# A two-stage kernel: waits in another order, a load without waits, unused matmuls, and an end in two ways

## The chip, the cores and the metric

The kernel runs on one core of one Trainium2 chip, as one program. The metric is the device time of one execution in microseconds (us). The core has five engines with a queue of instructions each: TensorE (PE; PEld is its weight load), VectorE (DVE), ScalarE (ACT), GpSimd (POOL) and SyncE (SP), which here only issues transfers (DMAs). The queues wait for one another by semaphores.

## What is computed

Cross attention, and then a mixture of eight experts with two picks for each token, both with a residual. Shapes: 32 x 128 tokens of 256, context of 192, 16 heads of 64, hidden size 1024.

```python
def _L0_xattn_ref(x, context, Wq, Wk, Wv, Wo, bo):
    q = (x @ Wq).reshape(B, Nq, h, dh)
    k = (context @ Wk).reshape(B, Nk, h, dh)
    v = (context @ Wv).reshape(B, Nk, h, dh)
    scores = jnp.einsum('bqhd,bkhd->bhqk', q, k) * scale
    attn = jax.nn.softmax(scores, axis=-1)
    out = jnp.einsum('bhqk,bkhd->bqhd', attn, v).reshape(B, Nq, h * dh)
    return out @ Wo + bo
...
def _L0_ffn_ref(x, Wg, bg, W1, b1, W2, b2, gamma, beta):
    logits = jnp.einsum('btd,de->bte', x, Wg) + bg
    top2_vals, top2_idx = jax.lax.top_k(logits, 2)
    scores = jax.nn.softmax(top2_vals, axis=-1)
    combine = jnp.einsum('btk,btke->bte', scores, jax.nn.one_hot(top2_idx, E))
    h = jax.nn.gelu(jnp.einsum('btd,edh->bteh', x, W1) + b1[None, None], approximate=False)
    y = jnp.einsum('bteh,ehd->bted', h, W2) + b2[None, None]
    out = jnp.einsum('bted,bte->btd', y, combine)
    return _layer_norm(x + out, gamma, beta)
...
x = x + _L0_xattn_ref(_layernorm(x), ctx_768, ...)
x = x + _L0_ffn_ref(_layernorm(x), ...)
```

## The kernel before

The order of every engine's work is written out by hand: each engine has one program for each of two stages, and a barrier of all engines stands between the stages.

**Attention** (`attention`) takes the 32 batches in eight groups (`NG`) of four. A group's norm, projections, scores, softmax, values and output projection run in eight steps `m`, pipelined over the engines. Its routing follows one group later: TensorE turns the normed tokens `z` over (`transpose_routed`), multiplies by the gate's weights (`gate`), VectorE picks two experts (`routing_picks`), TensorE counts ranks (`rank`), VectorE makes places (`routing_places`), and POOL scatters each token's row to its expert's region in DRAM (`routed_in`), eight scatters a group. In the same stage POOL splits the experts' weights in two halves (hi and lo) and SyncE stores them to `w_split`. The last group has nothing behind it: its routing stands alone at the end of the stage. There TensorE also counts the tokens of each expert (`counted`, into a part of `s_ps`), VectorE works out tables (which region and which expert each of the 71 tiles has), SyncE and ScalarE pad the regions (`pad`, four transfers each), and SyncE loads the first two tiles (`tile`).

SyncE's program at the end of the stage is, in this order: load expert 0's biases and weights (`Ring.load`: two biases, then eight halves of weights, each behind a wait for all that came before); store the last group's tokens to `sum_dram` (the residual of the second part); four pads; store of `x2` plus beta to `out`; seven waits; the loads of the first two tiles. The code at the seven waits is quoted in the diff below.

**Experts** (`experts`) take 71 tiles of 128 rows, one behind another. TensorE multiplies by hi and lo halves in three products, ScalarE and VectorE do bias, gelu and the split, and POOL adds the 128 result rows into `sum_dram` with an indirect accumulating DMA (L1275). SyncE loads expert `e` when expert `e - 2` is done.

**The end** (in `experts`): SyncE loads eight groups of `x2` (`x2_all`) beside the last experts, and, when the last rows are added, eight groups of sums (`sum_all`). VectorE takes statistics of four groups (`bn_stats`, `bn_aggr`) and their inverse roots (`rsqrt_and_shift`), twice (`TAIL`); ScalarE scales and shifts each group (L1357), VectorE multiplies it by gamma (L1428) and adds `x2` (L1431), and SyncE stores it to `out` (L1257), which held `x2` plus beta until then. `ADDED`, which is 0, is the number of groups that are not to be added by VectorE.

Of the kernel before, what the change touches and what calls it, by code (L numbers as in the profile page):

```python
# [27 lines left out]
P = 128  # L28
# [23 lines left out]
TAIL = (4, 4)  # L52
ADDED = 0
TAIL_TILES = max(TAIL) * GB
# [123 lines left out]
class Ring:  # L178
# [8 lines left out]

    def load(self, eng, e):

# [5 lines left out]
        for n, to in enumerate((self.w1_hi, self.w1_lo, self.w2_hi, self.w2_lo)):  # L195
            for half in range(2):
                eng.wait_ge(self.came, done)
                cols = slice(half * (WIDE // 2), half * (WIDE // 2) + WIDE // 2)
                at = slice(r * WIDE + cols.start, r * WIDE + cols.stop)
                eng.dma_start(to[:, at].bitcast(F32), self.w_split[4 * e + n, :, cols]).then_inc(self.came, 16)  # L200
                done += 16
# [53 lines left out]
def attention(nc, x, ctx_in, Wq, Wk, Wv, Wo, bo, Wg, bg, beta, out, sum_dram, routed_in,  # L255
              W1, W2, w_split, ident, cells, weights, tables, tile, tile_in):
    with ExitStack() as ctx:
# [130 lines left out]
        def _(sp):  # L388
# [45 lines left out]
            def turn(g, more=True):  # L434
# [22 lines left out]
                if last:  # L457
                    drained(sp, g, ("q5", 0), ("k5", 0), ("v5", 0))
                    for half in piece_stored:
                        sp.wait_ge(half, (NG - 1) * (PIECES // 2) * 32)  # L460
                    weights.load(sp, 0)
                if not last:
# [34 lines left out]
            store_x2(NG - 1)  # L497
            sp.wait_ge(x2_stored, 16 * NG)
            sp.wait_ge(z_stored, 16 * NG)
            sp.wait_ge(padded, 16 * (E + 2))  # L500
            for half in piece_stored:
                sp.wait_ge(half, NG * (PIECES // 2) * 32)
            sp.wait_ge(tables_ready, 1)
            sp.wait_ge(scattered, 16 * 2 * GB * NG)
            for s in range(2):
                row = sp.value_load(tables.x_row[0:1, bass.ds(s, 1)], min_val=0, max_val=E * REGION)
                sp.dma_start(tile[:, s, :], routed_in[bass.ds(row, P), :]).then_inc(tile_in[s], 16)

        @block.gpsimd
# [473 lines left out]
        def _(pe):  # L983
# [136 lines left out]
            def rank(g):  # L1120
# [6 lines left out]
                i.then_inc(full[b], 1)  # L1127

            def turn(g):
                for m in range(NM):  # L1130
# [47 lines left out]
            project_out(NG, 1, False)  # L1178
            project_out(NG, 2, False)
            transpose_routed(NG)  # L1180
            gate(NG)
            rank(NG)

            pe.wait_ge(x2_ready, 2 * NG)
            mm(n_ps, ones_b[:, :], chosen_sum[:, :], start=True, stop=True).then_inc(counted, 1)


# [3 lines left out]
def experts(nc, routed_in, ident, cells, weights, tables, tile, tile_in, sum_dram, gamma, out):  # L1191
    with ExitStack() as ctx:
# [34 lines left out]
        sum_in = [sem(f"sum{g}_in") for g in range(NG)]  # L1227
        chain, norm_ready, normed = sem("norm_chain"), sem("norms_ready"), sem("normed")

        block = ctx.enter_context(nc.Block())  # L1230
# [30 lines left out]
        def _(pool):  # L1261
# [39 lines left out]
            step(SLOTS - 2, 1)  # L1301
            step(SLOTS - 1, 0)

        @block.scalar
# [56 lines left out]
        def _(dve):  # L1361
# [48 lines left out]

            def scale(i):

                first, count = sum(TAIL[:i]), TAIL[i]
                for n in range(count):
                    dve.wait_ge(sum_in[first + n], 16)
                    for b in range(GB):
                        last = nc.vector.bn_stats(stats[:, n * GB + b, :], sum_all[:, first + n, b, :])  # L1417
                link(last)
                for b in range(count * GB):
                    last = nc.vector.bn_aggr(mv[:, b, :], stats[:, b, :])  # L1420
# [5 lines left out]
            def finish(g):  # L1426
                dve.wait_ge(normed, g + 1)
                scale_by_gamma = nc.vector.tensor_tensor(sum_all[:, g, :, :], sum_all[:, g, :, :],  # L1428
                                                         gamma_all[:, :].unsqueeze(1).to_broadcast([P, GB, D]), ALU.mult)
                link(scale_by_gamma)  # L1430
                nc.vector.tensor_tensor(sum_all[:, g, :, :], sum_all[:, g, :, :], x2_all[:, g - ADDED, :, :], ALU.add).then_inc(finished, 1)  # L1431

            dve.wait_ge(params_in, 16)
            dve.wait_ge(x2_in, 16 * (NG - ADDED))
            scale(0)
            for i in range(1, len(TAIL)):
                scale(i)
                for g in range(sum(TAIL[:i - 1]), sum(TAIL[:i])):
                    finish(g)
            for g in range(NG - TAIL[-1], NG):  # L1440
                finish(g)
# [106 lines left out]
```

## Time and profile before

| | us |
|---|---|
| median of 3 runs (lowest to highest) | 1169.35 (1168.04 to 1172.87) |
| the profiled execution, own time | 1171.5 |
| its span, first to last instruction | 1169.7 |
| TensorE busy | 1054.1 (90%) |
| VectorE busy | 683.5 (58%) |
| POOL busy | 604.8 (52%) |
| ScalarE busy | 585.9 (50%) |

All rows come from the profiled execution, whose time lies 1.8 us above its span and 2.15 us above the median. Times in rows are us from the span's start. Busy shares are means over stages with different limits, so the stages are looked at one by one. A matmul's end is modelled, so distances between starts are safer than durations. The clock that a row gives is TensorE's granted clock as a share of its full level: 1.00 is 2.4 GHz, 0.50 is 1.2 GHz.

### The profile page before, as it was taken

How to read it: one execution, taken by the hardware profiler on the slowest of the kernel's cores; microseconds unless marked ns; L12 is line 12 of the kernel's file. 1: busy time of each engine (PE TensorE's matmuls, PEld its weight loads, DVE VectorE, ACT ScalarE, POOL GpSimd, SP SyncE). 2: the span in 40 equal slices, each digit the busy share in tenths (PEclk: the TensorE clock that was granted, in tenths of full speed). 3: DMA queues.
4: the chain of work that ended last, by engine and by line, in shares of the span. 5: the costliest groups of instructions: out<-in, count | busy, mean ns of one | idle time of the engine just before them, and what ended most of it. 6: DMA issues, size and time to landing. Idle time of an engine off the chain costs nothing. (4 is left out here: it accounts for less than half of the span.)

```text
span 1169.7 us, 27623 instructions
## 1 busy us (share of the span) xinstructions
PE 1054.1 (90%) x8003; PEld 919.0 (79%) x8004; DVE 683.5 (58%) x1591; ACT 585.9 (50%) x1423; POOL 604.8 (52%) x856
## 2 busy tenths in 40 slices
PE   4999999999999999999924999999999999999920
PEld 3788888888888888888823999998989999999910
DVE  4655666757567666665761555555445555555548
ACT  3766566666666666666512434433334344344314
POOL 1555767686876778767830343443333433434410
PEclk9999999999999999999956999999999999999965
DMA  8324254453524444243465436245545263762243
GB/s 243 136 91 145 75 182 143 145 168 102 183 103 139 166 129 167 77 166 127 141 198 186 116 91 156 36 99 148 164 132 144 41 169 74 182 212 36 34 156 143
DMA packets 97016, 156.28 MB, mean 134 GB/s; under 512 B 12880, under 2 KB 63440, under 8 KB 96976
## 3 DMA queue, kind: packets, MB, share of 16 engines
q1 hardware_dynamic: 73168, 128.36, 33.6%
q0 software_dynamic: 13296, 17.77, 8.4%
q10 hardware_dynamic: 10512, 9.65, 3.0%
q8 instruction: 22, 0.36, 0.1%
q14 instruction: 18, 0.15, 0.1%
HBM read 90.52 MB, written 65.22 MB: 133 GB/s over the span
## 5 line engine op out<-in xcount | busy, mean ns | idle before, releaser
L611 POOL TENSOR_TENSOR probs<-probs,row_rec 128x512 f32<-128x512 f32 x128 | 132.4, 1040 | 120.7 <-DVE row_rec L829 120.6
L1318 ACT ACTIVATE hid<-hid 128x512 f32<-128x512 f32 x142 | 89.8, 632 | 174.1 <-DVE hid L1380 174.1
L695 ACT ACTIVATE probs<-s_ps,neg_max 128x128 f32<-128x128 f32 x512 | 147.2, 386 | 42.9 <-DVE neg_max L892 42.9
L1447 PE MATMUL yo_ps<-w_hi,hT_hi 128*128 x568 | 165.1, 291 | 2.8 <-issue 1.7
L892 DVE TENSOR_REDUCE neg_max<-s_ps 128x4 f32<-128x512 f32 x128 | 82.4, 686 | 143.2 <-PE s_ps L1042 143.0
L1449 PE MATMUL yo_ps<-w_hi,hT_lo 128*128 x568 | 159.5, 281 | 0.0
L1448 PE MATMUL yo_ps<-w_lo,hT_hi 128*128 x568 | 159.2, 280 | 0.0
L207 POOL TENSOR_TENSOR cells<-cells 128x1 f32<-128x1 f32 x194 | 37.7, 194 | 228.0 <-DMA sum_dram<-y,token 105.7
L1313 ACT ACTIVATE hT_hi<-ht_ps 128x512 fp32r<-128x512 f32 x142 | 77.1, 595 | 118.9 <-PE ht_ps L1484 118.9
L1380 DVE TENSOR_TENSOR hid<-h_ps,b_all 128x512 f32<-128x512 f32 x142 | 98.2, 692 | 61.7 <-PE h_ps L1449 44.4
L1275 POOL DMA_INDIRECT sum_dram<-y,token x71 | 113.6, 1600 | 39.0 <-issue 31.6
L1447 PE MATMUL h_ps<-w_hi,rT_hi 128*128 x284 | 119.4, 421 | 4.3 <-DMA w_lo<-w_split 2.9
L1449 PE MATMUL h_ps<-w_hi,rT_lo 128*128 x284 | 113.4, 399 | 0.0
L1448 PE MATMUL h_ps<-w_lo,rT_hi 128*128 x284 | 113.3, 399 | 0.0
L1447 PEld LDWEIGHTS yo_ps<-w_hi,hT_hi 128*128 128x128 f32 x568 | 107.1, 189 | 3.8 <-issue 3.8
L828 DVE TENSOR_REDUCE row_sum<-probs 128x4 f32<-128x512 f32 x128 | 87.7, 685 | 37.8 <-ACT probs L695 35.3
L1448 PEld LDWEIGHTS yo_ps<-w_lo,hT_hi 128*128 128x128 f32 x568 | 107.3, 189 | 0.0
L1371 DVE TENSOR_TENSOR hT_lo<-ht_ps,hT_hi 128x512 fp32r<-128x512 f32 x142 | 91.5, 686 | 27.0 <-ACT hT_hi L1313 27.0
L1449 PEld LDWEIGHTS yo_ps<-w_hi,hT_lo 128*128 128x128 f32 x568 | 106.9, 188 | 0.0
L684 ACT ACTIVATE kT<-ring 128x512 f32<-128x512 f32 x64 | 38.3, 598 | 105.3 <-PE ring L1015 100.7
L594 POOL TENSOR_TENSOR piece_lo<-stage,piece_hi 128x512 fp32r<-128x512 f32 x64 | 82.4, 1288 | 5.3
L1286 POOL TENSOR_TENSOR b2w<-b_all,meta 128x256 f32 (+1 forms) x71 | 43.9, 618 | 75.7 <-PE h_ps L1449 75.7
(192 smaller groups left out, 2647.6 us busy)
## 6 DMA issues: line engine op xcount, KB each, us to landing
stage<-in_L_ffn_W SPq DMA_DIRECT2D x16, 1024.0 KB, 6.4
w_split<-piece_hi SPq DMA_DIRECT2D x64, 256.0 KB, 2.3
w_split<-piece_lo SPq DMA_DIRECT2D x64, 256.0 KB, 2.4
w_hi<-w_split SPq DMA_DIRECT2D x32, 512.0 KB, 3.4
w_lo<-w_split SPq DMA_DIRECT2D x32, 512.0 KB, 3.9
tile<-routed_in ACTq DMA_DIRECT2D x69, 129.0 KB, 2.1
tokens<-in_x SPq DMA_DIRECT2D x8, 512.0 KB, 3.5
x_bo<-in_x SPq DMA_DIRECT2D x8, 512.0 KB, 3.8
```

The lines of the kernel that those rows point to most:

```text
L594: pool.tensor_tensor(piece_lo[:, n % 2, :], src, piece_hi[:, n % 2, :].bitcast(F32), ALU.subtract).then_inc(piece_ready, 1)
L611: pool.tensor_tensor(probs[:, m % 2, a, :, :], probs[:, m % 2, a, :, :], row_rec[:, a, :].unsqueeze(2).to_broadcast([P, GB, P]), ALU.mult) ...
L695: last = nc.scalar.activation(probs[:, m % 2, a, b, :], s_ps[:, a, b, :], ACT.Exp, bias=neg_max[:, a, b:b + 1])
L828: link(nc.vector.tensor_reduce(row_sum[:, a, :], probs[:, m % 2, a, :, :], AX_X, ALU.add))
L892: nc.vector.tensor_reduce(neg_max[:, a, :], s_ps[:, a, :, :], AX_X, ALU.max, negate=True).then_inc(maxed, 1)
L1275: pool.indirect_dma_start(out=sum_dram, out_offset=bass.IndirectOffsetOnAxis(ap=token[:, j:j + 1], axis=0), in_=y[:, j, :], in_offset=None ...
L1318: nc.scalar.activation(hid[:, 512 * a:512 * a + 512], hid[:, 512 * a:512 * a + 512], ACT.Gelu).then_inc(h_ready, 1)
L1371: nc.vector.tensor_tensor(hT_lo[:, 4 * a:4 * a + 4, :], ht_ps[:, a, :, :], hT_hi[:, 4 * a:4 * a + 4, :].bitcast(F32), ALU.subtract).then_i ...
L1380: nc.vector.tensor_tensor(hid[:, 512 * a:512 * a + 512], h_ps[:, a, :], b1_all[:, bass.ds(ats[a], 512)], ALU.add).then_inc(h_biased, 1)
L1447: mm(out, a_hi, b_hi, start=start, stop=False)
L1448: mm(out, a_hi, b_lo, start=False, stop=False)
L1449: return mm(out, a_lo, b_hi, start=False, stop=stop)
```

## The change

Four edits. SyncE loads the first two tiles when the pads, the tables and the scatters are there, and does its other four waits behind them. Expert 0's ten transfers are issued without waits between them (`awaited=False`); the other experts keep theirs. TensorE runs matmuls whose result nobody reads, into a free half of `s_ps` (`keep_busy`): 24 ahead of the last group's transposes, 11 between its gate and its ranks, 64 behind the count. At the end, `ADDED` is 4: groups 0 to 3 are only multiplied by gamma, and POOL adds them onto `out` in DRAM with an accumulating DMA, while groups 4 to 7 go as before; VectorE multiplies groups 0 and 1 ahead of the second block of roots.

```diff
-ADDED = 0
+ADDED = 4
...
-    def load(self, eng, e):
+    def load(self, eng, e, awaited=True):
...
-                eng.wait_ge(self.came, done)
+                if awaited:
+                    eng.wait_ge(self.came, done)
...
-                    weights.load(sp, 0)
+                    weights.load(sp, 0, False)
...
             store_x2(NG - 1)
-            sp.wait_ge(x2_stored, 16 * NG)
-            sp.wait_ge(z_stored, 16 * NG)
             sp.wait_ge(padded, 16 * (E + 2))
-            for half in piece_stored:
-                sp.wait_ge(half, NG * (PIECES // 2) * 32)
             sp.wait_ge(tables_ready, 1)
             sp.wait_ge(scattered, 16 * 2 * GB * NG)
             for s in range(2):
                 row = sp.value_load(tables.x_row[0:1, bass.ds(s, 1)], min_val=0, max_val=E * REGION)
                 sp.dma_start(tile[:, s, :], routed_in[bass.ds(row, P), :]).then_inc(tile_in[s], 16)
+            sp.wait_ge(x2_stored, 16 * NG)
+            sp.wait_ge(z_stored, 16 * NG)
+            for half in piece_stored:
+                sp.wait_ge(half, NG * (PIECES // 2) * 32)
...
+            def keep_busy(n):
+
+                for _ in range(n):
+                    mm(s_ps[:, 1, :, :], wo_hi[:, 0, 0:P], xT_hi[:, 0, :], start=True, stop=True)
...
             project_out(NG, 2, False)
+            pe.wait_ge(expd, NG * (2 * NM))
+            keep_busy(24)
             transpose_routed(NG)
             gate(NG)
+            keep_busy(11)
             rank(NG)
...
             mm(n_ps, ones_b[:, :], chosen_sum[:, :], start=True, stop=True).then_inc(counted, 1)
+            keep_busy(64)
...
+            def add_out(g):
+                pool.dma_start(rows_of(out, g), sum_all[:, g, :, :], accum_op=ALU.add).then_inc(stored, 16)
+
+            for g in range(ADDED):
+                pool.wait_ge(scaled, g + 1)
+                add_out(g)
+            pool.wait_ge(stored, 16 * ADDED)
...
-                link(scale_by_gamma)
-                nc.vector.tensor_tensor(sum_all[:, g, :, :], sum_all[:, g, :, :], x2_all[:, g - ADDED, :, :], ALU.add).then_inc(finished, 1)
+                if g < ADDED:
+                    scale_by_gamma.then_inc(scaled, 1)
+                else:
+                    link(scale_by_gamma)
+                    nc.vector.tensor_tensor(sum_all[:, g, :, :], sum_all[:, g, :, :], x2_all[:, g - ADDED, :, :], ALU.add).then_inc(finished, 1)
...
-            scale(0)
-            for i in range(1, len(TAIL)):
-                scale(i)
-                for g in range(sum(TAIL[:i - 1]), sum(TAIL[:i])):
-                    finish(g)
-            for g in range(NG - TAIL[-1], NG):
+            statistics(0)
+            roots(0)
+            statistics(1)
+            finish(0)
+            finish(1)
+            roots(1)
+            for g in range(2, NG):
                 finish(g)
```

TensorE at the end of attention, before: the last rows of the output projection, the transposes of the last tokens, the gate, and the first pair of ranks.

```order
L1082 MATMUL y_ps<-w_lo,oT_hi 128x256
L1083 MATMUL y_ps<-w_hi,oT_lo 128x256
L1110 MATMUL ring<-ident,tokens 128x128 x8
L1117 MATMUL ring<-wg,zT 128x8 x8
L1125 MATMUL ring<-chosen,before 128x8
L1126 MATMUL ring<-sums,ones_b 128x8
```

The same place now; `s_ps<-xT_hi,w_hi` are the unused matmuls.

```order
L1083 MATMUL y_ps<-w_lo,oT_hi 128x256
L1084 MATMUL y_ps<-w_hi,oT_lo 128x256
L1133 MATMUL s_ps<-xT_hi,w_hi 128x512 x24
L1111 MATMUL ring<-ident,tokens 128x128 x8
L1118 MATMUL ring<-wg,zT 128x8 x8
L1133 MATMUL s_ps<-xT_hi,w_hi 128x512 x11
L1126 MATMUL ring<-chosen,before 128x8
L1127 MATMUL ring<-sums,ones_b 128x8
```

24 of them stand ahead of the transposes and 11 between the gate and the ranks; the real work keeps its order.

SyncE ahead of the first tile, before, with the semaphores that each instruction waits for: the store of `x2`, then the load of a register from the table and the first tile.

```order
L403 DMA out<-x 128x4x256 [waits beta_added]
L506 TENSOR_LOAD x_row [waits piece1_stored,piece0_stored,tables_ready,padded,scattered,z_stored,x2_stored]
L506 ISA x2
L507 ISA
L507 DMA tile<-routed_in 128x258
```

The same place now.

```order
L404 DMA out<-x 128x4x256 [waits beta_added]
L503 TENSOR_LOAD x_row [waits scattered,tables_ready,padded]
L503 ISA x2
L504 ISA
L504 DMA tile<-routed_in 128x258
```

Four of the seven semaphores are gone from the register load ahead of the first tile; they are waited for behind the second tile's load.

VectorE at the end, before: the last of the first block of roots, the second statistics, and the start of the second block.

```order
L251 SCALAR_TENSOR_TENSOR shift<-mv,rstd 128x16
L1417 BN_STATS stats<-sum_all 128x6 x16
L1420 BN_AGGR mv<-stats 128x2 x16
L241 TENSOR_SCALAR tmp<-mv 128x16
L242 TENSOR_SCALAR tmp<-tmp 128x16
```

The same place now.

```order
L252 SCALAR_TENSOR_TENSOR shift<-mv,rstd 128x16
L1436 BN_STATS stats<-sum_all 128x6 x16
L1451 TENSOR_TENSOR sum_all<-sum_all,gamma_all 128x1024 x2
L1443 BN_AGGR mv<-stats 128x2 x16
L242 TENSOR_SCALAR tmp<-mv 128x16
```

Two multiplies by gamma have moved in between the second statistics and the second block of roots. Behind that block, two more multiplies have no add behind them.

## Rows read from the trace of the kernel before

**Rows 1.** Stretch, length, busy PE PEld DVE ACT POOL, granted clock, DMA share, GB/s.

```profile
586.00:627.00 41.00, 6.09 (x34) 5.57 (x35) 18.83 (x89) 3.47 (x7) 11.68 (x13) 0.55 0.65 201
...
640.00:1119.00 479.00, 472.92 (x3228) 430.24 (x3228) 249.52 (x419) 188.90 (x417) 189.20 (x347) 1.00 0.46 113
```

**Rows 2.** TensorE's timeline: start, us, line, out<-in, count, [idle before <-releaser].

```profile
558.95 1.85 PE L1117 MATMUL ring<-wg,zT 128*128 128x8 f32 x16
...
593.20 1.97 PE L1110 MATMUL ring<-ident,tokens 128*128 128x128 f32 x8 [7.54 <-DVE tokens L942]
595.90 3.55 PE L1117 MATMUL ring<-wg,zT 128*128 128x8 f32 x16 [0.73 <-issue]
602.65 0.19 PE L1125 MATMUL ring<-chosen,before 128*128 128x8 bf16 x1 [3.20 <-DVE chosen_sum L865]
...
626.83 0.66 PE L1455 MATMUL rt_ps<-ident,tile 128*128 128x128 f32 x2 [23.77 <-PEq L257]
...
629.20 0.63 PE L1448 MATMUL h_ps<-w_lo,rT_hi 128*128 x1
...
633.47 0.63 PE L1449 MATMUL h_ps<-w_hi,rT_lo 128*128 x1
...
636.87 0.39 PE L1448 MATMUL h_ps<-w_lo,rT_hi 128*128 x1
...
639.21 0.39 PE L1449 MATMUL h_ps<-w_hi,rT_lo 128*128 x1
```

**Rows 3.** SyncE's own queue, 577 to 628 us: DMA issues in order of time.

```profile
578.42 0.34 SPq L192 DMA_DIRECT2D b_all<-in_L_ffn_b  x1
...
612.16 0.43 SPq L408 DMA_DIRECT2D sum_dram<-tokens  x1
614.73 5.14 SPq L385 DMA_DIRECT2D routed_in<-pads  x4
620.09 0.39 SPq L403 DMA_DIRECT2D out<-x  x1
624.23 1.49 SPq L507 DMA_DIRECT2D tile<-routed_in  x2
```

**Rows 4.** Landing times: all scatters of L604; the x2 store of 620.

```profile
DMA to landing us min/median/max: 2.4/3.8/7.0
...
out<-x SPq DMA_DIRECT2D x1, 512.0 KB, 3.4
```

**Rows 5.** POOL's timeline, the last scatters.

```profile
612.72 1.05 POOL L604 DMA_INDIRECT routed_in<-tokens,places_last  x1 [0.30 <-issue]
614.08 0.96 POOL L604 DMA_INDIRECT routed_in<-tokens,places_last  x1 [0.30 <-issue]
```

**Rows 6.** VectorE's timeline: the add of beta, and the end.

```profile
611.72 1.22 DVE L979 TENSOR_TENSOR x<-x,beta_all 128x1024 f32<-128x1024 f32 x1
...
1143.48 1.17 DVE L1420 BATCH_NORM_AGGREGATE mv<-stats 128x2 f32<-128x6 f32 x16
...
1147.40 1.22 DVE L1428 TENSOR_TENSOR sum_all<-sum_all,gamma_all 128x1024 f32<-128x1024 f32 x1
...
1165.42 1.23 DVE L1431 TENSOR_TENSOR sum_all<-sum_all,x_all 128x1024 f32<-128x1024 f32 x1
```

**Rows 7.** Single stretches, columns as in rows 1: clock, and DMA rates.

```profile
589.00:590.00 1.00, 0.00 (x0) 0.00 (x0) 0.83 (x7) 0.00 (x0) 0.69 (x2) 0.93 0.45 53
...
1122.00:1123.00 1.00, 0.00 (x0) 0.00 (x0) 0.00 (x0) 0.00 (x0) 0.00 (x0) 0.67 0.96 102
1133.00:1136.00 3.00, 0.00 (x0) 0.00 (x0) 2.86 (x23) 0.00 (x0) 0.00 (x0) 0.50 1.00 410
```

**Rows 8.** ScalarE's timeline at the end: four groups of four activations.

```profile
1147.40 7.97 ACT L1357 ACTIVATE sum_all<-sum_all,shift,rstd 128x256 f32<-128x256 f32 x16 [1.32 <-DVE shift L251]
```

**Rows 9.** POOL's scatter-adds (L1275): the last one, and all landings.

```profile
1119.94 1.59 POOL L1275 DMA_INDIRECT sum_dram<-y,token  x1 [0.93 <-DVE y L1387]
...
DMA to landing us min/median/max: 3.7/3.9/7.9
```

More of the change, by code:

```diff
@@ L1228, in experts @@
         chain, norm_ready, normed = sem("norm_chain"), sem("norms_ready"), sem("normed")
+        scaled, stored = sem("scaled"), sem("out_added")
         block = ctx.enter_context(nc.Block())
@@ L1409, in _, with statistics @@
             link = Links(dve, chain)
-            def scale(i):
+            def statistics(i):
                 first, count = sum(TAIL[:i]), TAIL[i]
@@ L1418, in scale, with roots @@
                 link(last)
+            def roots(i):
+                first, count = sum(TAIL[:i]), TAIL[i]
                 for b in range(count * GB):
```

## The prediction

> **What bounds the kernel now.** I read the windows by stage first. From 640 to 1119 us TensorE is busy 472.9 of 479 us at the full clock (1.00, which is 2.4 GHz): the expert stage is a chain of matmuls, 71 tiles long, and the change touches nothing in it. The reader should look at the row for 586 to 627 instead: 6.1 us of matmul in 41 us, clock 0.55 [rows 1]. Next come the engines' timelines of that gap, to see who holds it open. TensorE has two jobs in it, the transposes of the last group's tokens at 593.20 and its gate at 595.90, and then waits until 626.83 for the first routed tile [rows 2]. That tile is loaded by SyncE at 624.23, and SyncE is late for a reason of its own: from 578.42 it feeds expert 0's weights one half at a time, each half waiting for the one ahead, and the store behind them goes out only at 612.16, the pads at 614.73, the store of x2 at 620.09 [rows 3]. Its seven waits end with that store: 620.09 plus 3.4 us to landing [rows 4] is 623.5. POOL's scatters, the only transfers among those waits whose rows the loads really read, are all issued by 615.04 [rows 5]. Last I read VectorE's timeline of the end: statistics, then eight multiplies and eight adds back to back from 1147.40 to 1166.65 [rows 6], 19.25 us; the last store takes the remaining 3.05 us to the span's end at 1169.7.
>
> **Part 1: unused matmuls ahead of the transposes (24) and of the ranks (11).** They lie in idle time of TensorE: a 128x512 matmul starts every 0.234 us at the full clock (636.87 to 639.21, ten steps) and every 0.427 us at the half (629.20 to 633.47) [rows 2]. The 24 take 5.6 us after the last real matmul, whose end is 593.20 less 7.54, 585.66; they end at 591.3 and the tokens come at 593.1, so they delay nothing. TensorE's added wait, for the last exponentials, is met before that, since the last real matmuls use their result. In before the clock fell at 589.9 (a mean of 0.93 in that microsecond) [rows 7], 4.2 us after the last matmul, and the transposes took 1.97 us and the gate 3.55. One group earlier, at the full clock, the same gate takes 1.85 [rows 2]. With a pause of 1.9 us in place of 7.5 I expect the full clock: the gate is 1.7 us shorter, and the transposes, by the same ratio, 0.9, of which some 0.8 reaches the gate through ScalarE's copies. So everything behind the gate comes 2.5 us sooner (0 if the clock falls all the same). The 11 take 2.6 us, and VectorE needs 3.2 us from gate to picks (TensorE's wait before the ranks [rows 2]), so 0.6 us of cover is left; at the half clock they would take 4.7 and cost 1.5.
>
> **Part 2: SyncE's queue.** The eight weight transfers lose their waits; ten issues at some 0.4 us each put SyncE at the store of the tokens by 583 instead of 612.16. That store then waits for its data (593.1) and the pads for their rows. VectorE makes those right behind the places that POOL's scatters wait for, and the scatters begin at about 605 (614.08 less seven steps of 1.3), 602.5 after part 1. SyncE's four pads, 5.14 us in all [rows 3], are thus issued by some 609, and the x2 store at 610.5, behind VectorE's add (611.72 plus 1.22 less 2.5 [rows 6]). Of the seven waits, four move behind the tile loads, where only the barrier is queued behind them; the x2 store is home at 613.9, so they cost nothing. What is late next are the scatters: the eighth starts at 614.08 [rows 5], now 611.6. Scatters land 2.4 to 7.0 us after issue, median 3.8 [rows 4]; the 7.0 is this very last one, with two weight loads, a store and the pads beside it. With the loads gone I take the median: 615.4. In before the tile load followed its last landing by 0.7 us and TensorE's first transpose followed the load by 2.6 (624.23 to 626.83), which holds the load itself and the barrier between the two stages. So TensorE starts at 618.7 in place of 626.83: minus 8.1 us, of which part 1 is 2.5. Bounds by the landing: minus 9.5 and minus 4.9. The load of expert 0, 4.8 MB, is hidden: at the 200 GB/s of this stretch [rows 1] it is home by 603, and nothing wants it before 618. If its queue choked so that SyncE came late to the pads, each microsecond past 603 would show up in this sum.
>
> **Part 3: 64 unused matmuls behind the counts.** At the full clock they take 15.0 us, from 600.6 (602.65 less 2.5, and the ranks) to 615.6, so TensorE is free 3 us ahead of the tile. Their gift is the first expert tile: its 12 matmuls ran at the half clock, and at 0.234 in place of 0.427 us they give 2.3 us, the transposes ahead of them 0.3 [rows 2]. I count minus 2.6; 0 if the clock falls in the pause, which is 3.1 us to the transposes and 4.6 to the first matmul, against 4.2 seen. That is close, and it is a rival below.
>
> **Part 4: the end.** VectorE loses four adds of 1.23 us [rows 6] with their links: 4.95 us off the 19.25. Moving two multiplies ahead of the second root block only reorders it; the block is 3.92 us long (1143.48 to 1147.40), so ScalarE's second run starts at 1149.7 instead of 1147.40 and, at 2.0 us a group (7.97 for four) [rows 8], has group 4 ready at 1151.8, where VectorE asks for it at 1152.0. 0.2 us of cover: a miss costs tenths. VectorE ends at 1161.7, the last store at 1164.75. In exchange POOL issues four accumulating transfers of 512 KB, of which before has none. The nearest rows are POOL's scatter-adds of 128 KB in rows of 1 KB: 1.59 us to issue, 3.9 to landing [rows 9], and 102 GB/s where plain 4 KB rows move 410 [rows 7]. By these a group takes 1.3 us (plain) to 5.1 (as slow as the scatter-add) of all the DMA engines. The rows are 4 KB here, so I take 2.5. The first multiply is done at 1144.7, first bytes at 1147.7 (0.9 to notice, 1.6 to issue, 0.5 to start, as the last scatter-add shows), the fourth at 1152.1, first bytes at 1155: the last lands at about 1158.5, some 2.5 us later with three stores between, still ahead of 1164.75. Hidden, with 3.7 us of cover. At 5.1 a group the four alone end at 1168.7, with the stores at 1172.6: the end would lose its 4.95 and 2.9 more. Four residual loads less, beside the experts, are worth nothing: TensorE is the bound there.
>
> **A rule against it.** The row: while VectorE ran the two-input add of x2 and beta from 611.72 to 612.94, POOL's issue took 1.05 us, where its neighbour took 0.96 [rows 5]; that is 0.09 us. The Trainium skill, page SBUF — State Buffer, section Who interferes with whom, says that a VectorE instruction with two SBUF inputs contends with a GpSimd instruction that reads SBUF, and that the loser of the shared port blocks fully. By that rule, if writing descriptors counted as such, POOL's third and fourth issue would wait for VectorE's run of multiplies and adds; the same section excepts instructions that only write, and the row agrees with the exception.
>
> **Sum.** 1171.5 us is the profiled execution (span 1169.7), 2.15 above the median of the three runs, 1169.35. Minus 8.1, minus 2.6, minus 4.95 is minus 15.6: 1155.9 against the profile, **1153.7** against the median.
>
> **Rivals.** (a) The clock falls in the pause behind the 64: plus 2.6, 1156.3. For it: 4.6 us to the first real matmul, longer than 4.2. Against: two transposes lie between. (b) The accumulating transfers end last: at 3.5 to 5.1 us a group the span ends 1.5 to 7.8 us later, 1155 to 1161.5. For it: the factor of four between the two rates. Against: rows four times as long. (c) POOL cannot write descriptors while VectorE runs its two-input operations: the last two issues wait until 1161.7, take 3.2, and the last lands after 0.5, 2.5 and a receipt of 0.6, at 1168.5: plus 3.7, 1157.4. The row of 0.09 us speaks against it. The rule quoted above is its ground. (d) The change doesn't keep the clock up, which it says: the 64 then start at the half clock and last 27 us, from 603 to 630, and TensorE starts 3.5 us later than before; with the 4.95 of the end and the 2.6 of the warm tile still gained, 1165. (e) Slower: an accumulating transfer pays the whole 3.9 us of a scatter-add for each 128 KB, in series on POOL's one queue. A group then takes 15.6 us, the four 62 from 1145.5, to 1208; less the 10.7 gained ahead of it and with the 1.8 around the span that is 1199, or 1197 at the median. It decides from 8.7 us a group, where 1145.5 plus four groups less 10.7 passes the old end. Against it: the 3.9 holds 1.6 of issue and about 1 us of fixed landing, which a long transfer pays once.
>
> **How the numbers follow.** Forecast 0.53, (a) 0.18, (b) 0.15, (c) 0.05, (d) 0.05, (e) 0.04. The low end, 1150.5, is the early landing (1.4 us) and the spread of the runs before; the high end, 1160.5, takes in (a), (c), nearly all of (b), and a scatter that lands late (3.2). 0.5% is 5.8 us, about what a measurement can tell from no change. Below 1163.5 lie the forecast and (a) to (c): 0.91. Within 0.5%: (d), 0.05. Slower: (e), 0.04.
>
> **What would show it.** Part 1: transposes near 1.1 us and gate near 1.85 at a clock of 1.00, logits 2.5 us sooner. Part 2: the store of the tokens near 593, the pads from 603, the tile load near 616 with a scatter as its last wait. Part 3: the 64 in 15 us, a first expert tile with steps of 0.234 us. Part 4: last add near 5 us sooner relative to the first statistics, four POOL issues whose landings come ahead of the last store. The forecast is wrong if TensorE's first tile comes later than 622, if the 64 take over 20 us, or if the span ends on POOL's queue.

## The result and the profile after

| | kernel before | changed kernel | predicted |
|---|---|---|---|
| median, us (lowest to highest, 10 runs each, side by side) | 1170.5 (1168.0 to 1173.5) | 1162.9 (1160.1 to 1166.7) | 1153.7 |
| ratio to before, 95% interval | 1 | 0.9935 [0.9919, 0.9951] | 0.9866 |
| span of the profiled execution, us | 1169.7 | 1161.8 | |

The change is worth 0.65%, 7.6 us, about half of the 15.6 us of the forecast and above the end of its range, 1160.5.

**The clock.** The stretches after, to be held against [rows 1] and [rows 7]; the columns are those of rows 1.

```profile
586.00:627.00 41.00, 31.17 (x133) 24.60 (x131) 19.05 (x90) 3.95 (x9) 11.65 (x13) 0.84 0.64 200
589.00:590.00 1.00, 1.00 (x6) 0.82 (x5) 0.83 (x6) 0.00 (x0) 0.69 (x2) 1.00 1.03 415
...
593.00:594.00 1.00, 0.84 (x5) 0.84 (x6) 0.10 (x1) 0.79 (x2) 0.00 (x0) 0.67 1.06 345
595.00:599.00 4.00, 3.27 (x17) 3.29 (x16) 0.00 (x0) 0.60 (x1) 0.00 (x0) 0.50 0.99 357
604.00:619.00 15.00, 15.00 (x72) 11.94 (x68) 8.80 (x33) 0.00 (x0) 7.80 (x8) 1.00 0.69 178
...
624.00:626.00 2.00, 0.37 (x2) 0.29 (x2) 0.16 (x1) 0.00 (x0) 0.00 (x0) 0.51 0.00 0
```

TensorE is busy 31 of 41 us instead of 6, and its mean clock there is 0.84 instead of 0.55. But the half level (0.50, 1.2 GHz) still lies where real work runs: over the gate (595 to 599; the mean of 0.67 from 593 to 594 puts the fall at 593.3) and over the first tile (from 624). TensorE's timeline after, which answers to [rows 2], says the same by instruction:

```profile
585.43 5.76 PE L1133 MATMUL s_ps<-xT_hi,w_hi 128*128 128x512 f32 x24
593.16 1.85 PE L1111 MATMUL ring<-ident,tokens 128*128 128x128 f32 x8 [1.98 <-DVE tokens L943]
595.74 3.55 PE L1118 MATMUL ring<-wg,zT 128*128 128x8 f32 x16 [0.73 <-issue]
599.15 4.81 PE L1133 MATMUL s_ps<-xT_hi,w_hi 128*128 128x512 f32 x11
603.80 0.18 PE L1126 MATMUL ring<-chosen,before 128*128 128x8 bf16 x1
...
604.04 15.17 PE L1133 MATMUL s_ps<-xT_hi,w_hi 128*128 128x512 f32 x64
625.63 0.66 PE L1482 MATMUL rt_ps<-ident,tile 128*128 128x128 f32 x2 [6.42 <-PEq L258]
```

The 24 closed the pause ahead of the transposes from 7.54 to 1.98 us, and the gate still takes 3.55, as before. The 11 ran at the half clock, past the point where VectorE had the picks ready: the ranks come at 603.80 instead of 602.65, and the first scatter 1.0 us later, counted from the transposes (606.05 less 593.16, against 605.12 less 593.20). The 64 ran at the full clock and ended at 619.2; then TensorE waited 6.42 us.

**The barrier.** SyncE's queue after, which answers to [rows 3]:

```profile
593.13 0.40 SPq L409 DMA_DIRECT2D sum_dram<-tokens  x1
606.61 5.72 SPq L386 DMA_DIRECT2D routed_in<-pads  x4
613.92 0.39 SPq L404 DMA_DIRECT2D out<-x  x1
620.68 1.49 SPq L504 DMA_DIRECT2D tile<-routed_in  x2
625.58 0.34 SPq L192 DMA_DIRECT2D b_all<-in_L_ffn_b  x1
```

The queue moved the way that was forecast, and its end not as far: the store at 593.13 instead of 612.16, the x2 store at 613.92 instead of 620.09 (forecast 610.5), the tile loads 3.55 us sooner, at 620.68 (forecast near 616). TensorE's first tile came only 1.20 us sooner. What stands between is seen in a view that the prediction had not opened, the instructions of the line on which the block ends (engine, op, count: ns min/median/max, first start in us). After:

```profile
L258 PEldq DRAIN  x1: 4358/4358/4358, 614.9 to 614.9; - x1
L258 POOLq COMPARE_BRANCH  x1: 41/41/41, 619.9 to 619.9; - x1
L258 POOLq DRAIN  x1: 5308/5308/5308, 620.0 to 620.0; - x1
...
L258 SPq DRAIN  x1: 7/7/7, 622.5 to 622.5; - x1
L258 SPq EVENT_SEMAPHORE  x1: 17/17/17, 625.5 to 625.5; - x1
```

and of the kernel before:

```profile
L257 POOLq COMPARE_BRANCH  x1: 41/41/41, 621.1 to 621.1; - x1
L257 POOLq DRAIN  x1: 5303/5303/5303, 621.2 to 621.2; - x1
L257 SPq DRAIN  x1: 124/124/124, 625.8 to 625.8; - x1
L257 SPq EVENT_SEMAPHORE  x1: 17/17/17, 626.7 to 626.7; - x1
```

POOL's last statement in the block waits for its own scatters. When the last one has landed, it branches (621.1 before, 619.9 after) and drains for 5.30 us, and only then opens the barrier for all. TensorE had drained by 619.2, SyncE was there at 622.5; POOL came at 625.3. Before, SyncE came at 625.9 and POOL at 626.5: two paths, 0.6 us apart, and the change shortened one. The Trainium skill, page Perfetto Trace Analysis, section Sequencer-only Instruction (DRAIN, etc), says that the profiler's start of such an instruction is when its semaphores are satisfied; by that the 5.3 us are the drain's own, no wait for a semaphore. The trace agrees: the drain starts 0.1 us behind the branch.

**The end.** VectorE's last operations, and landings of SyncE's stores (L1268) and POOL's accumulating transfers (L1316), which answer to [rows 6] and [rows 9]:

```profile
1154.42 1.22 DVE L1451 TENSOR_TENSOR sum_all<-sum_all,gamma_all 128x1024 f32<-128x1024 f32 x1
1155.68 1.23 DVE L1457 TENSOR_TENSOR sum_all<-sum_all,x_all 128x1024 f32<-128x1024 f32 x1
```

```profile
L1268 SPq DMA_DIRECT2D out<-sum_all x4: 332/336/348, 1149.7 to 1156.9; - x4
...
DMA to landing us min/median/max: 4.4/5.2/6.7
```

```profile
L1316 POOL DMA_DIRECT2D out<-sum_all x4: 847/866/934, 1140.3 to 1147.6; - x4
...
DMA to landing us min/median/max: 5.5/8.0/9.7
```

The accumulating transfers cost POOL 0.87 us each to issue, and then 5.5 to 9.7 us to land. The stores beside them take 4.4 to 6.7 us (the kernel before: 2.6 to 2.7).

**The balance by stretch.** The same five stretches were read from the timelines of each profiled run: A, token transposes to first tile's transposes, and in it A1, to the first scatter; B, from there to the first output group of that tile; C, to the issue of the sum loads; D, to the end of the last addition; E, to the end of the span. All us; the ratio has its 95% interval.

| run | A1 | A | B | C | D | E | ratio |
|---|---|---|---|---|---|---|---|
| before | 11.92 | 33.63 | 13.39 | 483.6 | 42.83 | 3.05 | 1 |
| changed | 12.89 | 32.47 | 12.49 | 482.2 | 36.58 | 4.89 | 0.9935 [0.9919, 0.9951] |
| e1 no POOL wait | 12.87 | 28.56 | 12.47 | 482.9 | 37.94 | 3.95 | 0.9896 [0.9873, 0.9918] |
| e2 no 64 | 12.89 | 31.29 | 13.27 | 481.8 | 37.31 | 3.93 | 0.9919 [0.9904, 0.9934] |
| e3 32 first | 11.56 | 30.34 | 13.14 | 481.6 | 37.51 | 3.01 | 0.9918 [0.9902, 0.9934] |
| e4 end only | 11.92 | 33.38 | 13.37 | 481.3 | 37.27 | 4.31 | 0.9950 [0.9933, 0.9966] |
| e6 no 11 | 11.01 | 30.31 | 12.80 | 481.9 | 37.18 | 3.88 | 0.9920 [0.9905, 0.9935] |
| e7 two added up | 12.84 | 31.85 | 12.70 | 482.1 | 39.64 | 3.02 | 0.9955 [0.9941, 0.9969] |
| e8 no accumulation | 11.73 | 30.29 | 12.77 | 482.0 | 36.79 | 3.07 | 0.9931 [0.9915, 0.9946] |
| e9 no unused | 11.89 | 30.56 | 12.78 | 484.4 | 37.27 | 3.08 | 0.9938 [0.9922, 0.9954] |
| e10 queue only | 11.92 | 30.30 | 13.19 | 481.5 | 42.32 | 3.07 | 0.9962 [0.9949, 0.9975] |
| e11 no wait only | 11.91 | 32.64 | 12.41 | 481.4 | 43.42 | 3.05 | 0.9996 [0.9986, 1.0007] |
| e12 queue, no wait | 11.92 | 27.45 | 12.53 | 481.6 | 42.74 | 3.05 | 0.9947 [0.9934, 0.9961] |
| e5 combined | 9.46 | 25.27 | 10.93 | 484.5 | 37.25 | 3.08 | 0.9882 [0.9860, 0.9904] |
| e13 combined, none | 11.89 | 27.66 | 12.51 | 482.1 | 37.57 | 4.52 | 0.9925 [0.9911, 0.9939] |
| e14 combined, 24 | 10.02 | 25.78 | 11.00 | 482.8 | 37.22 | 3.05 | 0.9899 [0.9883, 0.9914] |
| e15 combined, between | 9.46 | 25.69 | 12.32 | 483.5 | 37.18 | 3.09 | 0.9885 [0.9870, 0.9900] |
| e16 the same, 76 | 9.47 | 26.10 | 10.96 | 482.6 | 37.28 | 3.09 | 0.9881 [0.9860, 0.9902] |

From before to after A gives 1.16, B 0.90, D 6.25, E takes back 1.84. C gives 1.39, but of the edits C holds only the four loads of `x2` that fall away, and it runs from 481.3 to 484.5 over the runs without an order (481.4 to 481.6 in e10 to e12, which keep all eight loads). The stretch ahead of A moves as much: the transposes start at 590.3 to 595.1. So a single trace holds 3 to 5 us that can be laid to no edit, and the effects below are read from A, B, D and E, and from the ratios.

### The profile page after: what moved, and what is told of

The parts are those of the page before. It is cut to its first block and busy times, and to the rows that moved or that the text cites. A ratio compares the mean times of both kernels' runs of the same rounds, so it can differ in the third digit from the quotient of the medians.

```text
span 1161.8 us, 27816 instructions
## 1 busy us (share of the span) xinstructions
PE 1078.1 (93%) x8102; PEld 937.9 (81%) x8103; DVE 678.6 (58%) x1587; ACT 585.8 (50%) x1423; POOL 608.1 (52%) x860
```

## The experiments

**What holds the barrier (e1, e2).** e1 takes POOL's wait away; SyncE waits for the same semaphore ahead of its tile loads.

```diff
             scatter(NG - 1, ALL_PICKS)
-            pool.wait_ge(scattered, 16 * 2 * GB * NG)
```

> The changed kernel without GpSimd's own wait for its scatters at the end of the first block; SyncE waits for them all the same before its tile loads, so nothing is left out. Theory D (GpSimd's drain, 5.31 us in the changed kernel from 620.03 and 5.30 us in the kernel before from 621.23, begins only when the last scatter has landed and now holds the barrier): the drain begins at 616.0, the barrier waits for SyncE (622.5), and TensorE begins at about 622.8 to 623.0 instead of 625.6, so the time is 2.6 to 3.5 us below that of the changed kernel, the end of that range if the first tile then also runs before the clock falls at 624.05. Within it, if the drain waits for the transfers itself, as the one at the end of the kernel before does (1119.71 to 1126.76, 3.0 us past the last landing at 1123.8), it lasts 6.8 us; if not, 5.3. Theory M (the 64 unused matmuls, or the fetch of TensorE's instructions behind them, hold the barrier): TensorE still begins at 625.6 and the time does not move. Theory N (the drain takes 5.3 us after the landing whatever is waited for): no move either, with a drain of 9.3 us.

```profile
L258 POOLq DRAIN  x1: 11934/11934/11934, 611.0 to 611.0; - x1
...
L258 SPq DRAIN  x1: 7/7/7, 622.9 to 622.9; - x1
```

The drain starts beside the scatters and ends at 622.9, with SyncE. A falls from 32.47 to 28.56 us, the ratio to 0.9896, its interval just clear of the changed kernel's. The drain also ends 2.7 us behind the last landing (620.2) instead of 5.5. e2 removes the other suspect:

```diff
-            keep_busy(64)
```

> The changed kernel without the 64 unused matmuls at the end of the first block. Theory D (GpSimd's drain holds the barrier): TensorE's first transposes still begin at 625.6; the first tile runs wholly at half clock, as in the kernel before, so its first output group comes 13.39 us after the first transposes instead of 12.49 and the time is about 0.9 us above that of the changed kernel. Theory M (the 64 hold the barrier): TensorE begins at about 623.2 and the time falls by 1.5 us or more.

TensorE then is idle from 604.2, and the barrier still comes 5.3 us and a little behind the last scatter: A is 31.29, 1.2 us less only because the last scatter landed sooner. B is 13.27, 0.8 more. By the trace theory D holds and M falls. The time, 0.9919 against 0.9935 with overlapping intervals, doesn't separate them; it shows no loss by the missing 64.

**Queue and wait, apart and together (e10, e11, e12).** The kernel before with the edits of SyncE's queue, without POOL's wait, and with both (the edits are those of the diff above and of e1).

> The kernel before with the edits of SyncE's queue alone (expert 0 loaded unbroken, tile loads first in the last waits). Theory D (the barrier follows the last scatter by a constant 5.56 us, GpSimd's branch and drain): the last scatter lands 2.7 to 3.9 us after its issue ended instead of 6.0, and TensorE begins 2.1 to 3.3 us sooner than in the kernel before; time about 2.7 us lower, 0.9977. Theory C, the prediction's own (TensorE begins 2.6 us after the first tile load is issued): 5 us lower, 0.9957, TensorE at 618 to 621.5 in place of 626.8.

> The kernel before without GpSimd's wait for its scatters at the end of the first block, and nothing else. Theory D: the barrier then follows SyncE's own queue, which in the kernel before reached it at 625.90 where GpSimd came at 626.58: 0.7 us sooner, a ratio of 0.9994, not to be told from no change; the trace is to show GpSimd's drain ending 2.7 us after the last scatter landed instead of 5.5. Rival: the drain grows to hold the barrier as before; no move.

> The kernel before with the edits of SyncE's queue and without GpSimd's wait. Theory D: both are needed for the gain that the prediction gave to the queue: TensorE begins 2.3 to 2.6 us after the first tile load is issued again, 5.5 to 6 us sooner than in the kernel before against 2.1 to 3.3 with the queue alone; time about 5.3 us lower, 0.9955. If the queue alone already gives that (Theory C), this run is within 0.5 us of it.

The line of the block's end in e10, then in e12:

```profile
L258 POOLq COMPARE_BRANCH  x1: 41/41/41, 616.9 to 616.9; - x1
L258 POOLq DRAIN  x1: 5303/5303/5303, 617.0 to 617.0; - x1
...
L258 SPq DRAIN  x1: 7/7/7, 619.5 to 619.5; - x1
```

```profile
L258 POOLq DRAIN  x1: 11818/11818/11818, 609.0 to 609.0; - x1
...
L258 SPq DRAIN  x1: 7/7/7, 620.7 to 620.7; - x1
```

A falls by 3.33 us with the queue, by 0.99 without the wait, by 6.18 with both: 1.9 us more than the two apart. In e10 SyncE stood at the barrier at 619.5 and waited 2.8 us for POOL. The times go the same way: 0.9962, 0.9996, 0.9947, though the intervals of the first and the last overlap, so that the 1.9 us rest on the traces. Theory C, the prediction's own, fell by the trace of e10: tile load at 617.69, TensorE at 622.64, 4.95 us behind it and not 2.6. In e12 the load is at 618.84 and TensorE at 621.10, 2.26 us.

**Is it the pause that lets the clock fall? (e3, e6, e9, e14, e15)** e3 has `keep_busy(32)` for `keep_busy(24)`.

> 32 unused matmuls in the first place instead of 24: they end at about 593.1, where the last normalised tokens are ready (593.16), so that the pause of 1.98 us is closed. Theory P (the clock fell at 593.33 because of this pause): the transposes take 1.1 us and the gate 1.85 instead of 3.55, the 11 then take 2.6 us instead of 4.81 and cost nothing, the scatters begin about 3.3 us sooner (2.5 from the gate, 0.9 from the 11), and the barrier follows them: the time is about 3 us below that of the changed kernel. Theory Q (a clock that falls here does so whatever runs up to 593.1, or it has to pay for the 24 sooner or later): gate 3.55 us, no change within 0.5 us.

```profile
584.89 7.63 PE L1133 MATMUL s_ps<-xT_hi,w_hi 128*128 128x512 f32 x32
592.61 1.09 PE L1111 MATMUL ring<-ident,tokens 128*128 128x128 f32 x8
594.49 2.68 PE L1118 MATMUL ring<-wg,zT 128*128 128x8 f32 x16 [0.79 <-ACT zT L712]
597.02 5.04 PE L1133 MATMUL s_ps<-xT_hi,w_hi 128*128 128x512 f32 x11
```

The result lies between P and Q: the transposes are at the full clock, but it falls at 595.45, in the gate, 3 us behind the last unused matmul. A1 gains 1.3 us; the time, 0.9918, is not to be told from the changed kernel's. e6 drops the 11 (`-            keep_busy(11)`).

> The changed kernel without the 11 unused matmuls between gate and ranks. Theory L (they ran at half clock, 4.81 us where 3.4 were free, and held the ranks up): the ranks follow at 602.65 as in the kernel before, the scatters and the barrier 0.9 us sooner, the time 0.9 us below that of the changed kernel. Theory K (they raise the clock again for the 64): the 64 take longer, some of them at half clock, and the first tile's warm stretch changes: time within 0.3 us of the changed kernel or above it.

The ranks follow VectorE at once; A1 is 11.01, 1.9 less than in the changed kernel, of which some 0.9 is the 11 and the rest transposes at the full clock by chance (the clock fell at 594.39, behind them). L holds in the trace; 0.15% in the time are within the intervals. e9 is the changed kernel without any of the 99 unused matmuls.

> The changed kernel without any of the 99 unused matmuls. Theory U (as they stand they are worth next to nothing: the gate ran 3.55 us with and without the 24, the 11 at half clock held the ranks up by 0.94 us, the 64 gave the first tile 0.8): transposes and gate as before, the ranks 0.9 us sooner, the first tile 0.8 us longer, the time within 0.5 us of the changed kernel, a ratio to the kernel before of about 0.9935. The prediction's sum gave them 5.1 us: 2.5 by the gate and 2.6 in the first tile; by that the time would be 5 us above the changed kernel, 0.998.

U holds: A1 is 11.89 us, as in the kernel before, B 12.78, and the time 0.9938 beside 0.9935. As they stand in the changed kernel, the unused matmuls are worth nothing that the time can tell.

The pause alone doesn't say when the clock falls. With the same 24 and the same pause of some 2.0 us, it fell 1.9 to 2.3 us behind the last of the 24 in the changed kernel, e1, e2 and e7, 3.9 us behind it in e6 and e8, and 5.0 in e14 below. Without any unused matmul it fell 2.8 to 4.5 us behind the last real one (before, e4, e9 to e13). What decides between these no run here shows.

**All of it together (e5, e13 to e16).** e5, on top of the changed kernel:

```diff
             scatter(NG - 1, ALL_PICKS)
-            pool.wait_ge(scattered, 16 * 2 * GB * NG)
...
-            keep_busy(24)
+            keep_busy(32)
             transpose_routed(NG)
             gate(NG)
-            keep_busy(11)
...
             sp.wait_ge(put, 16 * (NG - ADDED))
+            sp.wait_ge(stored, 16 * ADDED)
...
-            pool.wait_ge(stored, 16 * ADDED)
```

> The changed kernel with four edits: GpSimd doesn't wait for its scatters at the end of the first block, 32 unused matmuls instead of 24 in the first place, none in the second place (11 before), and at the end SyncE instead of GpSimd waits for the accumulating transfers, so that GpSimd's last drain (3.73 us) runs beside them. If the steps add: 3.0 us from the wait (TensorE at 623.2 instead of 625.6 in the run without it), 1.3 from the 32 (start of the scatters 20.62 us after the first unused matmul in the changed kernel, 19.28 with 32), 0.9 from the 11, up to 0.4 at the end; together 5.2 to 5.6 us below the changed kernel, a ratio to the kernel before of about 0.989 (0.9935 less 0.0046). Rival: without the 11 the clock is still at its lower level when the 64 begin, they end past 622 and TensorE comes last to the barrier: then 1 to 3 us of it are lost.

```profile
585.11 7.62 PE L1132 MATMUL s_ps<-xT_hi,w_hi 128*128 128x512 f32 x32
592.87 1.09 PE L1110 MATMUL ring<-ident,tokens 128*128 128x128 f32 x8
594.75 1.92 PE L1117 MATMUL ring<-wg,zT 128*128 128x8 f32 x16 [0.78 <-ACT zT L711]
599.87 0.19 PE L1125 MATMUL ring<-chosen,before 128*128 128x8 bf16 x1 [3.19 <-DVE chosen_sum L865]
...
600.13 17.38 PE L1132 MATMUL s_ps<-xT_hi,w_hi 128*128 128x512 f32 x64
618.14 0.44 PE L1480 MATMUL rt_ps<-ident,tile 128*128 128x128 f32 x2 [0.63 <-DMA tile<-routed_in]
```

With these four edits more, the trace comes to every price of the prediction: A1 less 2.46 (2.5 forecast), A less 8.36 (8.1), B less 2.46 (2.6), D and E together less 5.55 (4.95). The 64 began at the half clock and so, by chance and not by design, ended 0.6 us ahead of the tile, and the clock then stayed full until 1113.6. The ratio 0.9882 is 1155.6 us beside 1169.2 of before, 13.5 us: less than the 16.4 that these add up to, and less than the 15.8 by which this profile's span is shorter than before's. e13 takes all unused matmuls out of e5, e14 puts the 24 back:

> The combined kernel (GpSimd without its wait, SyncE waiting for the accumulating transfers) without any unused matmuls. Theory W (they are worth what the trace of the combined run shows): the first scatter 11.9 us after the token transposes instead of 9.46, the first tile 12.4 to 13.4 us instead of 10.93, the time 4 to 5 us above the combined kernel, a ratio to the kernel before of about 0.992. Theory X (the gains in that trace are chance): ratio within 0.002 of 0.988.

> The combined kernel with 24 unused matmuls in the first place instead of 32, so that the pause of 1.98 us ahead of the transposes is there again. Theory P (the pause decides): the clock falls by the gate's start, the gate takes 3.5 us, the first scatter comes 11.0 to 11.9 us after the transposes, the time 1.5 to 2.5 us above the combined kernel. Theory Q (when the clock falls doesn't hang on the pause): gate at the full clock or fallen, time within 0.5 us of the combined kernel.

e13 is at 0.9925, 0.4% above e5 and its kin, and its A1 and B are 11.89 and 12.51: theory W. In this setting the unused matmuls are worth 4.0 us by A1 and B of the traces, and about 5 by the times. In e14 the pause of 1.97 us is back, and the clock fell in the gate (2.49 us), 5 us behind the 24; A1 lies between, 10.02, the time is not to be told from e5. P's gate of 3.5 us and its A1 of 11.0 us or more didn't come out, so e14 doesn't show that the pause decides. e15 puts matmuls into the waits around the gate, on top of e5:

```diff
             transpose_routed(NG)
+            keep_busy(3)
             gate(NG)
+            keep_busy(7)
```

> The combined kernel with 3 more unused matmuls between the transposes and the gate, in a wait of 0.78 us, and 7 between the gate and the ranks, in a wait of 3.2 us that they fill to 1.6 at the full clock and 3.0 at the half. Theory P: the clock holds through the gate, 1.9 us, and into the 64, which then take 15.2 us instead of 17.4; time equal to the combined kernel to 1 us lower. Theory Q: the clock falls all the same in or behind the gate, whose 16 matmuls of 8 columns follow; gate 2.7 to 3.5 us, time 1 us above the combined kernel.

```profile
592.16 1.92 PE L1117 MATMUL ring<-wg,zT 128*128 128x8 f32 x16
593.94 1.86 PE L1132 MATMUL s_ps<-xT_hi,w_hi 128*128 128x512 f32 x7
...
597.53 15.17 PE L1132 MATMUL s_ps<-xT_hi,w_hi 128*128 128x512 f32 x64
615.98 0.42 PE L1482 MATMUL rt_ps<-ident,tile 128*128 128x128 f32 x2 [3.28 <-PEq L258]
```

The gate is at the full clock, and so are the 64; they end 3.3 us ahead of the tile, the clock falls at 617.35, and B is 12.32 again. e16 has 76 for 64:

> The combined kernel with 3 and 7 unused matmuls around the gate, and 76 instead of 64 at the end, 2.8 us more, which close all but 0.5 us of the pause ahead of the first tile. Theory R (a short pause keeps the clock): no fall between 590 and 1105, the first output group 10.9 to 11.0 us after the first tile's transposes instead of 12.32, time 1.4 us below the run with 64, a ratio of about 0.9873. Rival: TensorE is now itself the last at the barrier in some runs, and what the first tile gains is lost ahead of it: time within 0.5 us of the run with 64 or above it.

The clock doesn't fall from 49 to 1114 us, B is 10.96. The time, 0.9881, is the same as that of e15 and e5: 1.4 us of B, 0.12%, are less than these intervals tell apart.

**The end (e4, e7, e8).** e4 is the kernel before with the end of the changed kernel, e7 the changed kernel with `ADDED = 2`, e8 the changed kernel without the four accumulating transfers, which leaves four of the eight groups of the output without their normalised part.

> The kernel before with the end of the changed kernel alone (four groups accumulated, statistics and roots in the new order). Theory E (the end is worth what the traces of the two kernels show: VectorE 32.45 to 27.42 us, the wait for the third group's statistics 1.65 to 0.38, the last store 3.06 to 4.89 us after the last addition): 4.4 us below the kernel before, that is 1166.0 beside 1170.4, a ratio of 0.9962. Theory F (the 1.2 us of the wait for the statistics come from where the tiles fall, not from the end): 3.2 us, 0.9973. If the end alone is worth all of the change, the rest is worth nothing: 7.6 us, 0.9935.

> The changed kernel with two groups accumulated and six added, instead of four and four. Theory S (the accumulating transfers, landing 1145.8 to 1157.3 in the changed kernel, slow the last stores: 4.89 us from the last addition to the end of the span instead of 3.06): VectorE has two additions more, 2.46 us, the accumulation is over by about 1150 and the last store is back at 3.06: 0.6 us above the changed kernel. Theory V (the last stores take 4.9 us for another reason): 2.5 us above it.

> The changed kernel without its four accumulating transfers, so that the output of four of the eight groups lacks its normalised part; all else stays, the four scaled groups too. Theory S (these transfers slow the last stores, and GpSimd's drain behind them, 1157.50 to 1161.23, ends with the last store): the span ends 3.06 us after the last addition instead of 4.89, 1.8 us below the changed kernel. Theory V (they don't): still 4.9 us after it.

Landings of the stores in e8:

```profile
L1268 SPq DMA_DIRECT2D out<-sum_all x4: 332/335/348, 1146.7 to 1153.9; - x4
...
DMA to landing us min/median/max: 2.6/2.6/2.7
```

The end alone gives 0.50% [0.34, 0.67]: F, 0.9973, is out; E fits, and that the end was worth all of the change isn't excluded by the time. S holds for the stores: 2.6 us without the transfers and with two of them, 4.4 to 6.7 with four in the changed kernel. But over the twelve traces with four only the first store is slow each time (5.7 to 7.1 us); the last one takes 2.6 us in six of them (e3, e5, e9, e14, e15, e16) and 3.4 to 4.4 in the others. So E is 3.01 to 4.89 us, 3.66 in the mean: the transfers cost the end 0 to 1.8 us, not always 1.8. That fits e8, whose time is no lower than the changed kernel's (0.9931 and 0.9935). e7 loses 3.06 us in D and saves 1.87 in E against the changed kernel, whose E is the longest of the twelve; by the ratios it is 2.3 us slower, near V's number though the stores land as S says, and the intervals overlap. Two groups are no better than four.

## Why the prediction missed

Part 2 failed in one step: "TensorE's first transpose followed the load by 2.6 (624.23 to 626.83), which holds the load itself and the barrier". The 2.6 was read as a constant. In the kernel before, two paths to the barrier ended 0.6 us apart, SyncE's queue and POOL's drain, and the second is tied to the last landing, 5.5 us behind it. When SyncE's path got shorter, POOL's held TensorE: 4.95 us from the load in the changed kernel and in e10. Without POOL's wait it is 2.2 to 2.3 us (e1, e5, e12). Of the 5.6 us that the queue was to bring (8.1 less part 1's 2.5), it brought 3.3 alone (e10) and 1.2 in the profile of the changed kernel, where the 11 matmuls and the last scatter's landing lie in the same stretch; without POOL's wait it brings the rest (e12). The steps ahead of it were right: the store near 593, pads behind the places, a scatter as the last wait. The tile load at 620.68 instead of 616.1 is part 1's 2.5 and the 11's 1.0, and a landing of about 4.8 us from issue where 3.8 was taken.

Part 1 failed at "With a pause of 1.9 us in place of 7.5 I expect the full clock". The clock fell 2.1 us behind the last of the 24, 0.2 us into the transposes, not the 4.2 us that the one row of before had shown. Why it fell so soon stays open. The step on the 11 had named the consequence, "at the half clock they would take 4.7 and cost 1.5"; they took 4.81 and cost 1.0. So part 1 was a loss of 1.0, not a gain of 2.5. Rival (d) was built on a clock that falls here, but priced the 64 at the half clock, which they were not: the clock had come back under the 11.

Part 3 had the right price and the wrong condition, and said so: rival (a)'s step, with 0.18, is what happened. The clock fell 4.8 us behind the 64. B gained 0.9, and even that is not theirs for sure, since e11 and e12, which have none, show 12.41 and 12.53. In e5 and e16, where the pause is under 1 us, B gains 2.5.

Part 4: VectorE's share was right, 5.0 of the 6.25 us of D in this pair (32.45 to 27.42; the rest is a shorter wait for the third group's sums, 1.65 to 0.38). In the mean of all traces D falls by 5.5 (four runs with eight additions, 42.83; twelve with four, 37.30). The accumulating transfers landed 3.5 to 4.4 us apart rather than 2.5. The step that failed is "Hidden, with 3.7 us of cover". The cover was there: the last one landed at 1157.3, POOL drained for 3.73 us, to 1161.2, and the last store came at 1161.4, 4.1 us behind the last landing. Hidden they were not: the sum let the stores delay the transfers, and put at nothing what the transfers do to the stores, which landed up to 6.7 us after issue, the last one after 4.4 instead of 2.6. With 1.8 us that is near the lower end of rival (b) in size, but not its mechanism: the transfers didn't end last. Rival (c) is out: the third and fourth issue took 0.85 and 0.86 us beside VectorE's multiplies (1144.96 to 1148.46), no longer than the first two. By the rule of the Trainium skill, page SBUF — State Buffer, section Who interferes with whom, they would have had to wait if issuing counted as reading SBUF; they behave as that section's exception for instructions that only write. The prediction's own row for it was thin: the issue of 612.72 shared 0.2 us with the add, while the one of 611.46 shared 0.7 and took 0.96 like the others. Rival (e), 3.9 us per 128 KB, is out by a factor of four.

The sum: 8.1 became 1.2, 2.6 became 0.9, 4.95 became 4.4 (D less E); the remaining 1.4 of the 7.9 us of the two spans is C, which is within its scatter over the runs.

## What to carry to other kernels

Ahead of a barrier between blocks, list for every engine when it gets there and what its last wait hangs on, the sequencer's drains among it, before a distance to the barrier is taken as a constant; the second path may be 0.6 us away. A gain that needs TensorE's clock can't be counted on behind a pause of 2 us: ahead of the first tile the clock held in the three traces where the pause was under 1 us (e5, e14, e16) and fell in all seven where the 64 ended 2.5 to 6.4 us short of it, with B at 12.3 to 13.1 us, not to be told from the 12.4 to 13.4 of the runs without them. Transfers that replace additions at the end have to be counted against the last stores too, which took up to 7.1 us beside them instead of 2.6.

## What was not expected of the hardware

- POOL's drain behind its scatters took 5.30 to 5.31 us in every run where it began after the last landing, and 11.8 to 15.8 us where it began beside the scatters (e1, e5, e11 to e16). There it ended 2.6 to 2.8 us behind the last landing wherever the trace tells the landing, instead of 5.5; it didn't wait for SyncE, which in e11 came 1 us later. So part of its time can run beside the transfers. What it does in that time no row shows.
- The delay from the last full matmul to the fall of the clock was no constant: 4.2 us in before and 2.8 to 4.5 in six other runs with the same matmuls there, 2.1 in the changed kernel, 2.9 in e3, where the transposes and a part of the gate ran in between, 5.5 in e5, where all of both did.
- Where the first tile began at the half clock, the full clock came back 5.0 to 8.0 us behind its first transposes (e11 and e4; 7.4 in before), so that B varied from 12.4 to 13.4 us at the same instructions.
- An accumulating transfer of 512 KB in rows of 4 KB cost POOL 0.87 us to issue, half of a scatter-add of 128 KB [rows 9], and in the changed kernel the four landed 3.5 to 4.4 us apart (2.5 to 5.0 in the other traces).
